# GpSimd's power one stream ahead, and one VectorE instruction over two tiles, in a 30-step row-normalised iteration

### Which function is being tuned?

```python
def step(h, _):
    h = h + 0.01 * jnp.tanh(h)
    h = h * jax.nn.sigmoid(h)
    h = _layernorm(h, ln_w, ln_b)       # (h - mu) * rsqrt(var + 1e-5) * w + bias
    h = jnp.einsum('bsc,dc->bsd', h, W) + b
    return (h, None)
x, _ = jax.lax.scan(step, x, None, length=N_ITERS)   # N_ITERS = 30
```

### What does the change do?

GpSimd issues the power of stream s + 1 before it scales stream s, so the root it scales with was made one instruction earlier; the very first power stands alone, and the last round leaves out the power beyond the end. VectorE scales its two tiles with one tensor_tensor of 128 x 256, whose second operand is the pair of roots, each repeated 128 times by a stride of zero, in place of two tensor_scalar of 128 x 128.

```diff
-            def iteration(base):
+            def power(base, s):
+                pool.wait_ge(it_var, base + (s + 1))
+                nc.gpsimd.tensor_tensor(it_rstd[s % 8][:, :], it_vars[s % 4][:, :], minus_half[:, 0:TILES],
+                                        ALU.pow).then_inc(it_pow, 1)
+
+            def iteration(base, end=False):
                 for s in range(STREAMS):
-                    pool.wait_ge(it_var, base + (s + 1))
-                    nc.gpsimd.tensor_tensor(it_rstd[s % 8][:, :], it_vars[s % 4][:, :], minus_half[:, 0:TILES],
-                                            ALU.pow).then_inc(it_pow, 1)
+                    if not end or s + 1 < STREAMS:
+                        power(base, s + 1)
                     pool.wait_ge(it_pow, base + (s + 1))
                     nc.gpsimd.tensor_tensor(values[s][:, 0:POOL_TILES, :], values[s][:, 0:POOL_TILES, :],
                                             wide(it_rstd[s % 8][:, 0:POOL_TILES]), ALU.mult).then_inc(it_scaled, 1)

+            power(0, 0)
             iteration(0)
-            with pool.Fori(STREAMS, STEPS, STREAMS) as q:
+            with pool.Fori(STREAMS, STEPS - STREAMS, STREAMS) as q:
                 iteration(q)
+            iteration(STEPS - STREAMS, end=True)
...
                         dve.wait_ge(it_pow, m + 1)
-                        for t in range(POOL_TILES, TILES):
-                            last = nc.vector.tensor_scalar(values[r][:, t, :], values[r][:, t, :],
-                                                           it_rstd[r % 8][:, t:t + 1], None, ALU.mult)
-                        last.then_inc(it_scaled_v, 1)
+                        nc.vector.tensor_tensor(values[r][:, POOL_TILES:TILES, :], values[r][:, POOL_TILES:TILES, :],
+                                                wide(it_rstd[r % 8][:, POOL_TILES:TILES]), ALU.mult
+                                                ).then_inc(it_scaled_v, 1)
```

### What did one profiled run look like?

The page is one execution under the profiler, slowest core; times in us unless marked ns, Lnnn a source line. Parts: engine busy times, 40 slices in busy tenths (PEclk is TensorE's granted clock), DMA queues, the critical chain, the costliest instruction groups (busy, mean ns, idle before and its releaser), DMA issues.

```text
span 2481.9 us, 61267 instructions
## 1 busy us (share of the span) xinstructions
PE 2369.7 (95%) x19696; PEld 2308.8 (93%) x19953; DVE 2068.3 (83%) x5803; ACT 1883.0 (76%) x2317; POOL 2019.6 (81%) x1718
## 2 busy tenths in 40 slices
PE   6929999999999999999999999999998999999999
PEld 6819999999999999999999999999988899999999
DVE  6999999999999999999999999996877344444443
ACT  3889999999999999999999999975654333333333
POOL 5869999999999999999999999997667644444444
PEclk9969999999999999999999999999998999999999
DMA  9200000000000000000000000011334555555554
GB/s 251 90 0 1 0 0 0 0 0 0 0 0 0 0 0 0 0 0 0 0 0 0 0 0 0 0 30 38 114 117 147 198 214 211 210 214 212 208 213 151
DMA packets 124232, 162.43 MB, mean 65 GB/s; under 512 B 14638, under 2 KB 77258, under 8 KB 124144
## 3 DMA queue, kind: packets, MB, share of 16 engines
q1 hardware_dynamic: 115056, 144.26, 17.5%
q0 software_dynamic: 9088, 17.14, 2.0%
HBM read 36.35 MB, written 24.58 MB: 25 GB/s over the span
## 4 chain that ended last, share of the span: by engine, by line
DVE 58%; PE 32%; issue 6%; ACT 2%; POOL 1%; DMA 0%; SPq 0%; DVEq 0%; POOLq 0%; ACTq 0%
DVE pair_stats L690 26%; DVE state L775 20%; PE psum L1505 11%; PE psum L1514 11%; DVE state L756 7%; PE psum L1327 4%; PE psum L1317 2%; DVE it_vars L694 2%; PE psum L1478 1%; ACT state L1168 1%; DVE x_stats L690 1%; DVE resid L802 1%; PE psum L1495 1%; DVE state L771 1%; POOL sorted_rows L622 1%
## 5 line engine op out<-in xcount | busy, mean ns | idle before, releaser
L1327 PEld LDWEIGHTS psum<-w_ffn,turned 128*128 128x128 f32 x7680 | 1009.6, 192 | 36.1
L1327 PE MATMUL psum<-w_ffn,turned 128*128 128x128 f32 x7680 | 1013.1, 275 | 12.8 <-issue 0.2
L573 POOL TENSOR_TENSOR it_rstd<-it_vars,minus_half 128x8 f32<-128x8 f32 x480 | 785.7, 1637 | 0.0
L576 POOL TENSOR_TENSOR state<-state,it_rstd 128x768 f32<-128x768 f32 x480 | 708.2, 1475 | 37.6
L690 DVE BATCH_NORM_STATS2 pair_stats<-state 128x6 f32<-128x256 f32 x1920 | 685.3, 418 | 0.0
L1317 PE MATMUL psum<-ident,state 128*128 128x128 f32 x4352 | 594.0, 280 | 54.8 <-DVE state L771 44.4
L775 DVE SCALAR_TENSOR_TENSOR state<-state,psum 128x1024 f32<-128x1024 f32 x464 | 560.6, 1208 | 0.5 <-ACT state L1160 0.3
L1317 PEld LDWEIGHTS psum<-ident,state 128*128 128x128 f32 x4352 | 476.2, 142 | 71.8 <-issue 54.5
L1163 ACT ACTIVATE state<-state 128x1024 f32<-128x1024 f32 x480 | 512.6, 1068 | 29.3 <-DVE state L771 9.1
L1151 ACT COPY turned<-psum 128x1024 f32<-128x1024 f32 x480 | 485.7, 1012 | 56.9 <-PE psum L1317 19.6
L1160 ACT ACTIVATE state<-psum 128x1024 f32<-128x1024 f32 x464 | 481.3, 1037 | 0.0
(11 more groups left out here) (236 smaller groups left out, 1844.0 us busy)
## 6 DMA issues: line engine op xcount, KB each, us to landing
adjT<-resid SPq DMA_DIRECT2D x312, 320.0 KB
resid<-in_x_dram SPq DMA_DIRECT2D x16, 512.0 KB, 7.2
state<-in_adj_dram SPq DMA_DIRECT2D x16, 512.0 KB, 7.2
adjT<-sorted_rows SPq DMA_DIRECT2D x91, 66.5 KB, 1.9
resid<-sorted_rows SPq DMA_DIRECT2D x65, 66.5 KB, 1.9
resid<-in_L_ffn_W_dram SPq DMA_DIRECT2D x16, 256.0 KB
adjT_dram<-adjT SPq DMA_DIRECT2D x7, 512.0 KB, 4.5
adjT<-adjT_dram SPq DMA_DIRECT2D x7, 512.0 KB, 3.5
```

The source lines that it names most:

```text
L573: nc.gpsimd.tensor_tensor(it_rstd[s % 8][:, :], it_vars[s % 4][:, :], minus_half[:, 0:TILES], ALU.pow).then_inc(it_pow, 1)
L576: nc.gpsimd.tensor_tensor(values[s][:, 0:POOL_TILES, :], values[s][:, 0:POOL_TILES, :], wide(it_rstd[s % 8][:, 0:POOL_TILES]), ALU.mult).t ...
L1327: last = nc.tensor.matmul(dst[:, t, :], stationary(t), moving(t), start=bias is None and m == 0, stop=m == len(terms) - 1, skip_group_chec ...
```

### How long did it take before?

| what | value |
|---|---|
| time, median of 3 | 2482.62 us |
| profiled execution: time, span | 2483.75 us, 2481.9 us |
| busy over the span: PE, DVE, ACT, POOL | 95%, 83%, 76%, 81% |
| busy in 300 to 600 us: PE, DVE, ACT, POOL | 297.48, 300.00, 287.32, 292.56 us |
| granted TensorE clock, 300 to 600 us | 1.00 of full speed |
| L573, POOL power, x480 | 785.7 us, 1637 ns each |
| L756, DVE scale of one tile, x960 | 321.0 us, 374 ns each |

### Did it help?

The edit cost 1.9% of the run time.

The changed kernel took 2529.09 us (median of 4 runs, 2525.57 to 2530.99) against 2482.30 us for the kernel before beside it: ratio 1.0188, 95% interval 1.0171 to 1.0204. It is 47 us slower where 22 us less was forecast. The profiled execution had a time of 2530.72 us and a span of 2528.7 us.

A forecast was written before the change was run, and what follows sets the result against it. GpSimd was taken to pace the kernel at 3.145 us a slot, with TensorE next at 3.09: 0.055 us off about 464 slots is 25 us, less 3 for loop ends, so 2482.6 - 22 = 2460 us, range 2450 to 2515.

The forecast's parts named there:

- GpSimd paces the kernel before, at 3.15 us a slot: Iteration before the change: GpSimd's power 1.64 us, scale 1.475 and turnaround 0.08, less 0.04 overlap, make 3.15 us.
- VectorE is held until GpSimd's scale is over: VectorE's pair of scales: 0.48 us early, 0.67 when started inside GpSimd's scale, ending 0.28 after that scale.
- GpSimd's slot falls to 1.64 + 1.475 - 0.08 = 3.03 us: GpSimd's slot after the change: power plus scale less 0.08 us, with the turnaround between them taken out.
- VectorE gains little but its hold shrinks: VectorE's single scale instruction: about 0.42 us estimated, near the pair's free 0.48, with less time held by GpSimd.
- TensorE is the next limit, at 3.09 us: Iteration after the change: TensorE, 99% busy, sets 3.09 us a slot, read from four early slots in 12.35 us.
- The strongest way to the other side: Rival in the iteration: powers wait for VectorE's variance, behind its held scale; 3.55 us a slot, about 2670 us; slower overall 0.31.
- The weaker form: Rival in the iteration: the longer VectorE instruction holds up GpSimd's power, 2490 to 2510 us; slower overall 0.31.
- the 25 us, before loop ends: Gain over the iteration: 0.055 us off each of about 464 slots, 25 us, before 3 taken off for loop ends.

### Why was the prediction wrong?

The main cause: VectorE's single 256-column instruction with two SBUF inputs gets in between GpSimd's scale and GpSimd's next power, and the power, 1.64 us by itself, takes 1.81 us. GpSimd paces the iteration at that length of power, so this sits in every slot behind the first 16: 3.213 us a slot in place of 3.145, 31.5 us of the 46.8. Another 12.8 us are lost before slot 16, where the power issued ahead is held by another VectorE instruction (last point below), and 2.5 us behind the last slot. The main cause is shown three ways: with that instruction alone, GpSimd's order unchanged, the kernel took 2567.2 us against 2482.4, with powers of 1.82 us; with the power ahead alone it took 2468.0, with powers of 1.69 us; and with the instruction cut into two of 128 columns, everything else as in the change, 2469.0 in place of 2529.1, with powers of 1.68.

Point by point:

- *GpSimd paces the kernel before, at 3.15 us a slot.* Right. With only the turnaround between its power and its scale taken out, the slot fell from 3.145 to 3.083 us.
- *VectorE is held until GpSimd's scale is over.* Right. In the changed kernel VectorE's instruction, 0.40 us when free, lasts 0.74 and ends 0.28 us after the scale; a variance of 0.16 us was stretched to 1.46. The Trainium skill's page "SBUF — State Buffer", section "SBUF: two separate sides", says that a VectorE instruction with two SBUF inputs and a GpSimd one that reads SBUF exclude each other on a shared port pair; for GpSimd's scale the trace agrees.
- *GpSimd's slot falls to 1.64 + 1.475 - 0.08 = 3.03 us.* This is the step that failed. It took the hold as one-way, VectorE waiting for GpSimd. When the scale ends, VectorE's waiting instruction goes first, and then the power waits for it. The slot came out at 1.81 + 1.47 - 0.07 = 3.21 us. Against the 3.09 of the forecast that is 0.12 us in each of 463 slots, 57 us, and with the 12.8 us of the start it makes up the miss of 69 us.
- *VectorE gains little but its hold shrinks.* The price was right (0.42 forecast, 0.40 measured free), but the hold was misjudged: the old pair and the new instruction both end 0.28 us after the scale, yet behind the pair the power took 1.64 us and behind the single one 1.81. The same 256 columns as two tensor_tensor held it to 1.68 us, although they ended later, and 128 columns alone also to 1.68: with two instructions the power has only the first to wait for.
- *TensorE is the next limit, at 3.09 us.* The number was right: 3.083 to 3.087 us in the four kernels with short VectorE scales and the power ahead, in which ScalarE's copy waited for TensorE's transposes and for nothing else (74.6 us from 300 to 1500 us with the power ahead alone). The reason given, that TensorE is 99% busy, was weak: TensorE was busy 300.00 of 300 us at a slot of 3.17 us too (VectorE's scale left out), and 297.9 at 3.33 (the single VectorE instruction alone). The stretch from which 3.09 was read, 194 to 206 us, is not one before VectorE ran into GpSimd either: at 171 us VectorE's pair already took 0.68 us inside GpSimd's scale. It is one in which additions came faster than GpSimd's powers, 3.09 against 3.16 us, and that is why it shows TensorE's pace.
- *The strongest way to the other side: GpSimd catches up, each power waits for a variance that GpSimd's scale holds, 3.55 us a slot.* This did not happen in the changed kernel. With VectorE's scale left out altogether such a ring did form, at 3.17 us a slot and 2505 us (a single run); it held VectorE's variance to 0.60 us.
- *The weaker form, a power held up, 2490 to 2510 us.* The right mechanism, given no sum. The slots from 16 on cost 31.5 us, which alone makes 2514, and the start cost 12.8 more.
- The start was not in the prediction. In eleven of the first 16 slots, with the power issued early, VectorE's variance was held to 1.46 us and ended with GpSimd's scale, VectorE's 1.21 us addition of two SBUF inputs went in 0.02 us ahead of the power and held it to 2.69 us: 4.17 us a slot. With the power ahead from slot 16 on alone (and VectorE's two old instructions), the kernel took 2456.9 us, 11 less than with it ahead everywhere. That is 26 us off the kernel before, near the 25 us, before loop ends, that the forecast expected of the change.

The halves do not add: 85 us slower alone and 14 faster alone would make 70 slower together, and it was 47. Alone, the power ahead frees only what TensorE's 3.083 us lets through, 0.06 us a slot. Beside the held power GpSimd is far from that limit, and it gains 0.11 us a slot (3.325 to 3.213): the turnaround of 0.08 and 0.03 more of overlap. The loss at the start comes off both.
